# A two-layer interaction kernel: the first unit's fields are transposed once and turned by matmuls with ones and zeros

## The diff under test

The rows of the first unit are copied twice beside each other by one instruction and transposed once, into 64 partitions of one PSUM bank. A float32r upper part (64 partitions) and, in the second 32 partitions, the lower part are made of it. Six float32r matmuls with matrices of ones and zeros (`turns`, written earlier by ScalarE into the end of `f1_lo`) give `a_ps` and the five turned chunks. The packed chunk comes first among the turning matmuls and the products; its matmul into `cur_ps` stands before chunk 3. The transpose of unit 1 follows the turning matmuls. The relu and the lower part of the first 128 columns are made apart from those of the other 384, and the loop's first eight steps wait for the first alone. The diff, without the declarations of semaphores:

```diff
@@ -134,11 +134,13 @@
         first = raw_end
         x_twice = scratch[:, first:first + J * 2 * FIELDS].rearrange("p (j f) -> p j f", j=J)
-        x_turned = (scratch[:, first + J * 2 * FIELDS:first + J * 2 * FIELDS + (CHUNKS + 2) * W]
-                    .rearrange("p (c j m) -> p c j m", c=CHUNKS + 2, j=J))
+        twice_eye = scratch[0:2 * FIELDS, first + J * 2 * FIELDS:first + J * 2 * FIELDS + 2 * FIELDS]
+        turns_at = FIELDS * FEATS - (CHUNKS + 2) * P
+        turns = f1_lo[0:2 * FIELDS, turns_at:FIELDS * FEATS].rearrange("p (k m) -> p k m", m=P)
+        x_first = cur_hi[0:2 * FIELDS, 1, :]
         a_first = sb("a_first", [P, W])
-        picks_at = first + J * 2 * FIELDS + (CHUNKS + 2) * W
+        picks_at = first + J * 2 * FIELDS + 2 * FIELDS
         small, pieces = [], []
         b_flat = b_rows[:, :, :].rearrange("p c n -> p (c n)")
         for per, fields in PICKS:
@@ -269,12 +279,9 @@
         first_of = [sum(len(fields) for _, fields in PICKS[:g]) for g in range(len(PICKS))]
         steps_to = [sum(per for per, _ in PICKS[:g + 1]) for g in range(len(PICKS))]
-        def turn(copy, c):
-            j0 = x_twice[:, :, 0:FIELDS]
-            offset, step = (0, 0) if c < 0 else (FIELDS // 2, 0) if c == LAST else (REP * c, 1)
-            src = bass.AP(j0.tensor, j0.offset + offset, [list(j0.ap[0]), [2 * FIELDS, J], [step, REP], [1, FIELDS]])
-            return copy(x_turned[:, c + 1, :, :].rearrange("p j (g f) -> p j g f", g=REP), src)
+        x_ps = y_flat[YB - 1]
+        FIRST_ORDER = [LAST] + list(range(CHUNKS))
         @block.sync
         def _(sp):
@@ -353,9 +360,7 @@
             for h in FIRST_GATHERS:
                 gather(h, 0)
             nc.gpsimd.memset(sums[:, 1, :, :], 0.0).then_inc(sums_done, SUMS0)
-            pool.wait_ge(doubled, 2)
-            for c in range(CHUNKS - 1, CHUNKS + 1):
-                turn(nc.gpsimd.tensor_copy, c).then_inc(turned[1], 1)
+            pool.wait_ge(doubled, 1)
             for h in range(GATHERS_AHEAD):
                 gather(h, 1)
@@ -413,12 +418,12 @@
                 pe.wait_ge(lo5_done, unit)
                 nc.tensor.transpose(a_ps[:, 0:P], x_tiles[unit // UPT % 2][:, dg, :, :], ident[:, :]).then_inc(transposed, 1)
-            def layer1(unit, c, first=False):
-                if c == 1 and not first:
+            def layer1(unit, c):
+                if c == 1:
                     pe.wait_ge(z1_added, unit)
                     pe.wait_ge(lo_done, unit)
                     pe.wait_ge(hi_done, unit)
-                if c == 0 and not first:
+                if c == 0:
                     pe.wait_ge(f0q_lo_done, 1)
                     pe.wait_ge(zq_hi_done, unit)
                     nc.tensor.matmul(cur_ps[:, :], f0q_hi[:, :], zq_hi[:, :], start=False, stop=False)
@@ -429,7 +434,7 @@
                     part = [lo_c <= c < hi_c for lo_c, hi_c in PARTS].index(True)
                     pe.wait_ge(products, unit * NP + part + 1)
                     nc.tensor.matmul(cur_ps[:, :], f0[:, c, :], z[:, c, :],
-                                     start=(c == (0 if first else 1)), stop=False)
+                                     start=(c == 1), stop=False)
                 else:
                     pe.wait_ge(lo5_done, unit + 1)
                     nc.tensor.matmul(cur_ps[:, :], f0p[:, :], zp[:, :], start=False, stop=True).then_inc(cur_done, 1)
@@ -456,21 +461,33 @@
             pe.wait_ge(eye_in, 16)
             pe.wait_ge(joined, len(PICKS))
-            for c in range(-1, CHUNKS + 1):
-                by_act = c < CHUNKS - 1
-                pe.wait_ge(turned[0] if by_act else turned[1], c + 2 if by_act else c - (CHUNKS - 2))
-                dst = a_ps if c < 0 else y_flat[c]
-                for j in range(J):
-                    last = nc.tensor.transpose(dst[:, j * P:(j + 1) * P], x_turned[:, c + 1, j, :], ident[:, :])
-                last.then_inc(first_transposed, 1)
-                if c < 0:
-                    pe.wait_ge(permuted, 1)
-                    nc.tensor.transpose(y_flat[YB - 1][:, 0:P], x_tiles[0][:, 1, :, :], ident[:, :]).then_inc(first_transposed, 1)
+            pe.wait_ge(doubled, 1)
+            for j in range(J):
+                last = nc.tensor.transpose(x_ps[0:2 * FIELDS, j * P:(j + 1) * P], x_twice[:, j, :], ident[:, :])
+            last.then_inc(first_transposed, 1)
+            pe.wait_ge(turns_done, 2)
+            pe.wait_ge(x_hi_done, 1)
+            pe.wait_ge(x_lo_done, 1)
+            for k, c in enumerate([-1] + FIRST_ORDER):
+                nc.tensor.matmul(a_ps[:, :] if c < 0 else y_flat[c], turns[:, k, :], x_first,
+                                 start=True, stop=True).then_inc(first_turned, 1)
+            pe.wait_ge(permuted, 1)
+            nc.tensor.transpose(x_ps[:, 0:P], x_tiles[0][:, 1, :, :], ident[:, :]).then_inc(first_xt, 1)
             pe.wait_ge(f0_folded, 2)
             pe.wait_ge(f0_parted, 3)
-            for c in range(CHUNKS + 1):
-                layer1(0, c, first=True)
+            for c in (0, 1, 2, LAST, 3):
+                if c == LAST:
+                    pe.wait_ge(lo5_done, 1)
+                    nc.tensor.matmul(cur_ps[:, :], f0p[:, :], zp[:, :], start=False, stop=False)
+                    continue
+                if c % 2 == 0:
+                    pe.wait_ge(first_even, c // 2 + 1)
+                else:
+                    pe.wait_ge(products, (c + 1) // 2 + 1)
+                last = nc.tensor.matmul(cur_ps[:, :], f0[:, c, :], z[:, c, :], start=(c == 0), stop=(c == 3))
+            last.then_inc(cur_done, 1)
             pe.wait_ge(xt_ready, 1)
             pe.wait_ge(f1_split, 1)
@@ -487,10 +504,10 @@
                             dg = (u + 2) % UPT
                             first_part = dg < (EARLY if unit + 2 < UPT else UPT // 2)
                             transpose(unit + 2, dg, 2 * ((unit + 2) // UPT) + (3 if first_part else 4))
-                        if q == 0:
+                        if unit == 0 and q == 0:
+                            pe.wait_ge(first_hi, 1)
+                        elif q == (SPT if unit == 0 else 0):
                             pe.wait_ge(hi_done, unit + 1)
-                            pe.wait_ge(lo_done, unit + 1)
                         if unit == 0 and q == SPT // 2:
                             pe.wait_ge(f1_split, 2)
                         before = bank_before(step)
@@ -504,6 +521,10 @@
                         lo = cur_lo[:, u % 2, j * P:(j + 1) * P]
                         nc.tensor.matmul(bank, hi, f1_hi[:, cols], start=True, stop=False)
                         nc.tensor.matmul(bank, hi, f1_lo[:, cols], start=False, stop=False)
+                        if unit == 0 and q == 0:
+                            pe.wait_ge(first_lo, 1)
+                        elif q == (SPT if unit == 0 else 0):
+                            pe.wait_ge(lo_done, unit + 1)
                         nc.tensor.matmul(bank, lo, f1_hi[:, cols], start=False, stop=True).then_inc(y_ready, 1)
             batch_tiles(pe, body)
@@ -572,7 +593,7 @@
                 nc.scalar.copy(zq_hi[:, :], z[:, 0, :]).then_inc(zq_hi_done, 1)
             def hi5(unit):
-                act.wait_ge(products, unit * NP + NP)
+                act.wait_ge(products, unit * NP + NP if unit else 1)
                 nc.scalar.copy(zp[:, :], a_ps[:, :]).then_inc(hi5_done, 1)
             def hi(unit, parity):
@@ -613,28 +634,40 @@
                     nc.scalar.copy(pieces[g][:, :, s, :], src).then_inc(cut, 1)
                 if g > 0:
                     copy_low(g - 1)
+            for r in range(2):
+                part = slice(r * FIELDS, (r + 1) * FIELDS)
+                src = ident[part, part]
+                src = bass.AP(src.tensor, src.offset, [list(src.ap[0]), [0, 2], [1, FIELDS]])
+                nc.scalar.copy(twice_eye[part, :].rearrange("p (h i) -> p h i", h=2), src).then_inc(eye_doubled, 1)
+            act.wait_ge(eye_doubled, 2)
+            row = list(twice_eye.ap[0])
+            src = bass.AP(twice_eye.tensor, twice_eye.offset, [row, [FIELDS // 2, 2], [0, REP], [1, FIELDS]])
+            nc.scalar.copy(turns[:, 0:2, :].rearrange("p k (g i) -> p k g i", g=REP), src).then_inc(turns_done, 1)
+            src = bass.AP(twice_eye.tensor, twice_eye.offset, [row, [REP, CHUNKS], [1, REP], [1, FIELDS]])
+            nc.scalar.copy(turns[:, 2:, :].rearrange("p k (g i) -> p k g i", g=REP), src).then_inc(turns_done, 1)
             act.wait_ge(f1_in, 16)
             nc.scalar.copy(f1_hi[:, :], f1_raw).then_inc(f1_hi_done, 1)
             copy_low(len(PICKS) - 1)
             act.wait_ge(gathered, 16 * len(FIRST_GATHERS))
             act.wait_ge(joined, len(PICKS))
-            for half in range(2):
-                nc.scalar.copy(x_twice[:, :, half * FIELDS:(half + 1) * FIELDS],
-                               rows[:, :, 0:J].rearrange("p h d -> p d h")).then_inc(doubled, 1)
-            act.wait_ge(doubled, 2)
```

(60 more changed lines are left out.)

## The computation

```python
# 512 samples, 32 fields of 32 numbers each, looked up in 32 tables
e = stack([tbl_h[ids[:, h]] for h in range(32)], axis=1)          # (512, 32, 32)
x0 = prev = e
for W in (filter_0, filter_1):                                      # (32*32, 128), (32*128, 128)
    z = einsum('bhd,bmd->bhmd', x0, prev).reshape(b, -1, d)
    prev = relu(einsum('bpd,pn->bnd', z, W))
    outs.append(prev)
z = sum(concatenate(outs, axis=1), axis=-1)                         # (512, 256)
h = maximum(concatenate([z, dense_ctx], axis=1) @ W_top1 + b_top1, 0)
h = maximum(h @ W_top2 + b_top2, 0)
y = h @ W_top3
```

## Baseline

| | |
|---|---|
| time, median of 3 runs | 876.8 us (876.51 to 877.47) |
| the profiled execution: its own time, its span | 878.12 us, 876.3 us |
| granted TensorE clock | 1.00 |
| busy: TensorE, VectorE, GpSimd, ScalarE | 854.0, 768.0, 732.9, 677.6 us |
| chain that ended last: share of TensorE | 96% |

### One profiled run, no edit

The page is one execution under the profiler, slowest core; times in us unless marked ns, Lnnn a source line. Parts: engine busy times, 40 slices in busy tenths (PEclk is TensorE's granted clock), DMA queues, the critical chain, the costliest instruction groups (busy, mean ns, idle before and its releaser), DMA issues.

```text
span 876.3 us, 14224 instructions
## 1 busy us (share of the span) xinstructions
PE 854.0 (97%) x3605; PEld 660.2 (75%) x3605; DVE 768.0 (88%) x2348; ACT 677.6 (77%) x2255; POOL 732.9 (84%) x412
## 2 busy tenths in 40 slices
PE   4699999999999999999999999999999999999998
PEld 2477778777777877777787777777777777787784
DVE  7699998888999888889988988899898989988883
ACT  6477888778778877778877777787977778787783
POOL 6758999998898999998898999998878778777872
PEclk9999999999999999999999999999999999999999
DMA  7332233321222332122233212223221222332000
GB/s 194 89 101 68 79 81 82 81 64 38 68 76 81 84 81 65 42 65 75 80 82 83 65 43 66 75 81 82 79 56 50 58 73 79 78 79 72 8 0 1
DMA packets 49199, 61.43 MB, mean 70 GB/s; under 512 B 11589, under 2 KB 23649, under 8 KB 49122
## 3 DMA queue, kind: packets, MB, share of 16 engines
q1 hardware_dynamic: 45410, 58.66, 24.6%
q0 software_dynamic: 3712, 1.91, 1.6%
HBM read 56.46 MB, written 4.07 MB: 69 GB/s over the span
## 4 chain that ended last, share of the span: by engine, by line
PE 96%; POOL 2%; issue 1%; ACT 1%; DMA 1%; DVE 0%
PE y_ps L506 27%; PE y_ps L507 27%; PE y_ps L505 27%; PE cur_ps L431 10%; POOL rows L344 2%; PE cur_ps L435 1%; PE y_ps L548 1%; PE cur_ps L424 1%; PE cur_ps L427 1%; PE cur_ps L425 1%; PE y_ps L464 0%; PE y_ps L531 0%; PE a_ps L414 0%; PE y_ps L539 0%; DMA rows<-tbl,ids_all 0%
## 5 line engine op out<-in xcount | busy, mean ns | idle before, releaser
L675 ACT ACTIVATE scaled<-y_ps,x 128x128 f32<-128x128 f32 x2048 | 586.2, 378 | 116.6 <-PE y_ps L507 110.5
L874 DVE SCALAR_TENSOR_TENSOR scaled<-y_ps,x,scaled 128x128 f32<-128x128 f32 x2048 | 563.5, 342 | 81.5 <-PE y_ps L507 74.2
L375 POOL TENSOR_TENSOR scaled<-scaled 128x2048 f32<-128x2048 f32 (+2 forms) x192 | 529.4, 2757 | 80.9 <-DVE scaled L874 57.5
L505 PE MATMUL y_ps<-f_hi,cur_hi 128*128 128x512 f32 x1024 | 439.4, 429 | 1.6 <-DVE cur_lo L727 1.6
L507 PE MATMUL y_ps<-f_hi,cur_lo 128*128 128x512 f32 x1024 | 400.0, 391 | 0.0
L506 PE MATMUL y_ps<-f_lo,cur_hi 128*128 128x512 f32 x1024 | 399.8, 390 | 0.0
L505 PEld LDWEIGHTS y_ps<-f_hi,cur_hi 128*128 128x128 f32 x1024 | 192.3, 188 | 64.4 <-DVE scaled L874 15.9
L506 PEld LDWEIGHTS y_ps<-f_lo,cur_hi 128*128 128x128 f32 x1024 | 192.3, 188 | 58.6 <-issue 22.4
L507 PEld LDWEIGHTS y_ps<-f_hi,cur_lo 128*128 128x128 f32 x1024 | 192.2, 188 | 40.9
L344 POOL DMA_INDIRECT rows<-tbl,ids_all x116 | 114.5, 987 | 33.4 <-issue 20.3
L431 PE MATMUL cur_ps<-z,f 128*128 128x512 f32 x194 | 98.8, 592 | 0.0
(11 more groups left out here) (93 smaller groups left out, 288.4 us busy)
## 6 DMA issues: line engine op xcount, KB each, us to landing
b_rows<-xt_dram SPq DMA_DIRECT2D x248, 128.0 KB
a_rows<-xt_dram SPq DMA_DIRECT2D x124, 64.0 KB, 1.9
b_rows<-xt_dram SPq DMA_DIRECT2D x124, 64.0 KB
xt_dram<-xt SPq DMA_DIRECT2D x62, 64.0 KB
rows<-tbl,ids_all POOLq DMA_INDIRECT x116
wt_sb<-wt SPq DMA_DIRECT2D x2, 512.0 KB, 4.4
scaled<-tbl SPq DMA_DIRECT2D x8, 112.0 KB
scaled<-tbl SPq DMA_DIRECT2D x4, 140.0 KB
```

What stands on the lines that cost most here:

```text
L375: nc.gpsimd.tensor_tensor(t[:, :, 0:half, :], t[:, :, 0:half, :], t[:, :, n - half:n, :], ALU.add).then_inc(pool_chain, 1)
L505: nc.tensor.matmul(bank, hi, f1_hi[:, cols], start=True, stop=False)
L675: mul = nc.scalar.mul(scaled[:, (u % 2) * J + j, row + r, :], y_ps[step % YB][:, r, :], x_tiles[t % 2][:, u, j, h:h + 1])
L874: nc.vector.scalar_tensor_tensor(a, y_ps[step % YB][:, r, :], x_tiles[t % 2][:, u, j, h:h + 1], a, ALU.mult, ALU.add).then_inc(macs, 1)
```

## Expected

TensorE bounds the main loop (854.0 us busy of 876.3), so only its start counts. The loop's first matmul comes 2.8 us sooner, the fifth step's wait costs 1.4, and 1.3 stay: 875.5 us, range 874.2 to 876.8.

## Measured

About level: a run takes 0.23% more time than it did.

The changed kernel takes 879.22 us (median of 11 runs, 877.93 to 879.83), the kernel before 877.02 beside it (11 runs, 876.51 to 878.07). The ratio is 1.0023, with a 95% interval of 1.0015 to 1.0031: 2.2 us slower, between 1.3 and 2.7. The forecast was 875.5.

The account below looks back on a forecast made before the run.

Parts of the forecast that it names:

- the term for the chunks: Layer 1 of the first unit, on TensorE: each chunk takes 3.63 / 4 = 0.91 us, the last ending near 40.0.
- The first turning matmul: On TensorE, after the upper and lower parts are made: 0.47 us, ahead of the copy into a_first.
- The products on VectorE: Ahead of layer 1's chunks: five products and the packed chunk's lower part, 0.6 to 0.69 us each, end near 38.4.
- the sum: Start-up times added from the last gathered row at 30.10 us to the loop's first matmul, near 40.4.
- The rest of the sum: At the loop's start: first matmul near 40.4 us in place of 43.24, with 1.3 of the 2.8 us kept.
- The wait at the loop's fifth step: TensorE waits 1.4 us for the second half of f1_lo on VectorE, which ends near 44.5.
- The strongest way to slower: Unit 1's transpose copied out near 35.5, not 33.24; VectorE waits 2.2 us, time about 879; slower by over 0.2%: 0.09.

## Looking back

### Why the prediction was wrong

The main cause is that TensorE worked at half its rate through most of the first unit's layer 1 in the changed kernel. The matmul of a chunk shows as two passes; a pass took 0.86 us there until about 40 us, where the kernel before had 0.43 for its chunks. With matmuls added whose sums nobody reads, enough to hold TensorE at full rate from the lookups to the chunks, the changed kernel took 876.49 us in place of 879.22, and the stretch from the copy of the rows to the last store fell from 845.71 to 843.24. Before the change that stretch was 844.67. So about 2.5 of the 3.7 us between the forecast of 875.5 and the measured 879.22 are TensorE's rate.

Point by point:

- The step that failed is the term for the chunks. The prediction took 0.91 us a chunk from the trace before and put it into the changed kernel, so that the last chunk would end near 40.0, 9.9 us behind the start of the copy of the rows. In the trace before the chunks followed 25 transposes with hardly a gap, and the weight loads show the rate rising just at the first chunk, from 0.34 to 0.19 us each. The change takes away 20 of those transposes. With four transposes, gaps of 2.0 and 1.5 us about them, and six turning matmuls, the rate had not risen when the chunks began; the first three took 4.54 us, 1.5 each, and the last ended at 41.93, 12.25 behind the start of the copy. That the transposes had brought up the rate before is read from their order in two traces; no run put them back.
- The first turning matmul was put at 0.47 us, the duration of a matmul of the loop at full rate. It took 0.76, and the five behind it 2.13, 0.43 each. The products on VectorE so ended 9.4 us behind the start of the copy, where the sum had 8.3; but TensorE had no idle time from the turning matmuls to the last chunk, so it was TensorE's own durations that counted.
- TensorE does not fall to half rate in the change; it starts there. In both kernels the first three float32r matmuls of 512 columns, near 5.5 us, took 1.62 us together; at full rate three took 0.94. A step of four lookup matmuls took 0.50 us up to 28 us; at full rate it took 0.34. That the lower rate is the one to start from the Trainium skill says on its page "TensorE: Matmul & The Clock Gate" (What's actually happening): "the default state is throttled, and activity releases the throttle." The traces here agree by these durations.
- The rest of the sum holds at full rate. It had the loop's first matmul 10.3 us behind the start of the copy, and a gain of 1.3 us (its own times give 1.4 to 1.5). With TensorE held at full rate it was 10.4 us (40.34 from 29.94), and the stretch to the last store was 1.4 us shorter than before the change (843.24 against 844.67).
- The wait at the loop's fifth step, said to cost 1.4 us of the 2.8 won, is there: TensorE sat idle 1.05 us ahead of it, for the second half of `f1_lo` on VectorE. So the fifth step is what counts, and the relu in two parts does not help it: from the last chunk's end to the start of that half VectorE and ScalarE took 2.25 us, where they took 1.86 with one relu. No run leaves this part of the change out.
- The strongest way to slower named the measured time, 879, by another mechanism: late data for unit 1. That the number fits is luck. VectorE had no idle time ahead of unit 1's products, and with that transpose copied out 3 us sooner the kernel still took 879.29 us.

Not all is found. Behind the copy of the rows the two kernels differ by 1.05 us in two executions of each; the medians differ by 2.2, with 1.3 at the low end of the interval. In all eleven profiled executions, of every kernel here, the time is the start of the copy, plus the stretch to the last store, plus 3.34 us within 0.01. If the stretch is that of the traces, the medians put the copy at 29.0 us before and 30.1 changed (an estimate), and 1.1 us of the loss would lie ahead of it; the other possibility is executions in which the rate rises later than in the two profiled. In the traces the copy began between 29.18 and 30.10 us in the two kernels, by how the gathers and lookups came out: where it began at 30.10 (before) and at 30.00 (changed), one of GpSimd's gathers had taken 1.6 us in place of 0.94. Four traces do not tell a shift of that start from scatter.

### What to carry to other kernels

A duration read from one trace holds for the rate at which TensorE ran there. Where a change takes work from TensorE ahead of a stretch that matters, ask whether that work is what had brought it to full rate; the weight loads of like matmuls, 0.34 or 0.19 us here, tell the rate of every stretch. Matmuls whose sums nobody reads, put where TensorE would be idle, can be worth more than their own time, but at half rate they must be counted at about twice their duration (0.43 us in place of 0.23 here): seven added matmuls in too short a gap pushed the chain back by 1.3 us.

### What the runs showed of the hardware that was not expected

The granted clock in the rows did not show the half rate at the start. From 37 to 38 us in the changed kernel the row of that stretch reads 1.00 (the number in front of the last two) while passes took 0.86 us:

```profile
37.00:38.00 1.00, 1.00 (x3) 0.48 (x2) 0.86 (x2) 1.00 (x3) 0.69 (x2) 1.00 0.16 22
```

In two executions with added matmuls, where the clock had risen once and fell again, the same view read 0.50 beside the same 0.86 us. So a 1.00 ahead of the first recorded fall was no evidence of full rate here.

The fall came without a long gap. In the run with matmuls from the lookups on, TensorE's idle times between 28 and 35 us were 0.8 us at the most, and the clock still went to half near 35.4 (the row from 35 to 36 us reads 0.69), just after the chunks had begun at 34.91.

Four transposes took 1.03 us at half rate and 0.60 at full. The last 16 of the kernel before ran at 0.23 each (3.67 us), which looks like full rate beside the loop's matmuls at 0.23, and was half: the load behind them still took 0.34.
